# A four-layer graph network kernel: some one-hot groups made on ScalarE, the evacuation ahead of the first blanks, and weight loads in chunk 1

**Profile.** One profiled execution on the slowest core, in us unless ns is written; L12 is line 12 of the kernel. 1 busy time (PEld: TensorE's weight loads), 2 busy tenths in 40 slices (PEclk: granted clock), 3 DMA queues, 4 the chain that ended last, 5 costly groups with the idle time before them and its releaser, 6 DMA issues.

```text
span 3995.3 us, 83936 instructions
## 1 busy us (share of the span) xinstructions
PE 3087.5 (77%) x26848; PEld 1830.6 (46%) x26848; DVE 3138.9 (79%) x6059; ACT 1776.8 (44%) x4120; POOL 2245.8 (56%) x2221
## 2 busy tenths in 40 slices
PE   0054588787878779999878599999977699999876
PEld 0022344343446644455447345545456355555464
DVE  6597588887888778888878588888877688888775
ACT  4302234444444635555435445555445345554444
POOL 6302437777775037777763137777761167777750
PEclk9996798898989989999999799999989899999987
DMA  7002677777786145555662245556660355556640
GB/s 208 16 0 71 226 252 243 236 248 247 255 276 232 33 136 183 174 181 192 202 225 80 66 153 180 171 184 198 209 228 18 108 177 184 172 190 204 207 162 33
DMA packets 237971, 675.66 MB, mean 169 GB/s; under 512 B 83870, under 2 KB 101002, under 8 KB 234826
## 3 DMA queue, kind: packets, MB, share of 16 engines
q1 hardware_dynamic: 126673, 426.42, 32.2%
q0 software_dynamic: 78400, 192.26, 15.7%
q10 hardware_dynamic: 32618, 54.15, 3.9%
HBM read 523.47 MB, written 153.60 MB: 169 GB/s over the span
## 4 chain that ended last, share of the span: by engine, by line
PE 24%; issue 23%; DVE 20%; POOL 13%; DMA 11%; ACT 5%; ACTq 3%; DVEq 1%; POOLq 0%; SPq 0%
PE bank L1867 11%; POOL rows L926 10%; DMA rows<-table,lists 9%; PE bank L1855 5%; PE bank L1952 3%; DVE scr L1434 3%; DVE scr L1423 2%; DVE accL L1502 2%; POOL accL L882 1%; PE bank L1937 1%; DVE accL L1498 1%; DVE RE L1213 1%; DVE scr L1421 1%; POOL accL L969 1%; DMA accL<-in_dst,scr 1%
## 5 line engine op out<-in xcount | busy, mean ns | idle before, releaser
L926 POOL DMA_INDIRECT rows<-table,lists x1828 | 1860.2, 1018 | 887.3 <-issue 508.2
L1867 PE MATMUL bank<-RE,split 125*64 125x482 bf16 x15600 | 1781.5, 379 | 245.0 <-ACT scr L631 239.7
L1867 PEld LDWEIGHTS bank<-RE,split 125*64 125x64 bf16 x15600 | 912.9, 113 | 1012.7 <-ACT scr L631 261.9
L648 ACT ACTIVATE bank<-bank 128x964 f32<-128x964 f32 (+1 forms) x676 | 625.8, 926 | 1120.8 <-DVE scr L1423 802.9
L1855 PE MATMUL bank<-RE,split 127*64 127x482 bf16 x7800 | 922.3, 373 | 188.9 <-DVE scr L1432 93.5
L1423 DVE TENSOR_TENSOR scr<-scr,bank 128x964 f32<-128x964 f32 x624 | 693.5, 1111 | 165.1 <-PE bank L1855 149.4
L667 ACT ACTIVATE split<-rows,masks 128x128 f32<-128x128 f32 x1828 | 596.5, 390 | 484.9 <-DMA rows<-table,lists 300.7
L1855 PEld LDWEIGHTS bank<-RE,split 127*64 127x64 bf16 x7800 | 444.3, 111 | 576.8 <-DVE scr L1434 112.0
L1434 DVE TENSOR_TENSOR scr<-scr,bank 128x964 f32<-128x964 f32 x624 | 692.3, 1109 | 6.6 <-ACT bank L648 4.0
L1497 DVE TENSOR_TENSOR accL<-accL,rows 128x192 f32<-128x192 f32 (+2 forms) x664 | 225.4, 339 | 251.1 <-DMA rows<-table,lists 248.1
L1502 DVE TENSOR_TENSOR accL<-accL,split 128x384 f32<-128x384 f32 (+2 forms) x664 | 345.3, 520 | 6.0 <-ACT split L667 4.8
(11 more groups left out here) (292 smaller groups left out, 2658.5 us busy)
## 6 DMA issues: line engine op xcount, KB each, us to landing
RE<-ohd SPq DMA_DIRECT2D x395, 602.5 KB
RE<-by_chunk SPq DMA_DIRECT2D x130, 602.5 KB
ohd<-RE SPq DMA_DIRECT2D x130, 602.5 KB, 4.2
rows<-table,lists POOLq DMA_INDIRECT x1828
left<-accL POOLq DMA_DIRECT2D x20, 1280.0 KB
dense_d<-scr ACTq DMA_DIRECT2D x104, 241.0 KB
split<-dense_d ACTq DMA_DIRECT2D x16, 625.0 KB, 6.2
table<-accL SPq DMA_DIRECT2D x18, 448.0 KB
```

Of the source, the lines that this page charges most:

```text
L648: nc.scalar.activation(got, got, ACT.Abs).then_inc(S["g_abs"], 1)
L926: nc.gpsimd.indirect_dma_start(ring[:, b * GC + k, :], None, table, bass.IndirectOffsetOnAxis(ap=lists[:, c:c + 1], axis=0)).then_inc(col_ ...
L1867: ins = nc.tensor.matmul(SB[h * D:(h + 1) * D, 0:CH], split[0:NP, k, q, h * D:(h + 1) * D], columns_of(k, NP), start=k == 0 and q == 0, st ...
```

**Starting point.**

| | us |
|---|---|
| median of 3 runs (3982.54 to 3998.06) | 3985.97 |
| the profiled execution | 3997.34 |
| its span, first to last instruction | 3995.3 |
| TensorE busy in it | 3087.5 (77%) |
| VectorE busy | 3138.9 (79%) |
| ScalarE busy | 1776.8 (44%) |
| GpSimd busy | 2245.8 (56%) |

**Reference program.**

```
h = maximum(layernorm(x), 0)                  # 6250 nodes x 64
for i in range(4):                            # four PNA layers
    msg = concat([h[src], h[dst]]) @ WM + bM  # 206250 edges, sorted by dst
    s, mean, std, var = segment sums of msg and msg*msg over dst
    mx, mn = segment_max(msg, dst), segment_min(msg, dst)
    agg = concat([mean, mx, mn, std, var, s])
    hu = concat([h, agg, agg * amp, agg * att]) @ WU + bU   # amp, att from the degree
    hm = leaky_relu(batchnorm(hu / sqrt(n)) @ Wmix + bmix, 0.01)
    h = relu(batchnorm(hm + h)) + h
return x + h
```

**Patch.** Six things:

1. **ScalarE makes three of ten one-hot groups** (g % 10 in 2, 5, 8) in chunks 1 to 12 of layer 0: Abs(steady * v - answers), then Relu(1 - that), both over 128 x 2410 in bf16, the second waiting for the first. `steady` is 0 and `unanswered` 0 in the row that is always one. VectorE skips these groups. Two semaphores now count groups (`cmp`, `cmp_a`), and `made(c, g)` names the one to wait for.
2. **`evacuate(c - 1)` stands ahead of the first `turn_blanks`** of chunk c, in all layers.
3. **`load_weights` goes out in 13 parts**, one after the blanks of each quad of chunk 1, instead of in one piece ahead of the first blanks of a layer.
4. **FIRST_SPAN** is (80, 630) instead of (100, 622).
5. **The bound** is begun earlier: `tall` ahead of the first split parts, `bound_down` ahead of the first sums, `row_of_falls` between the parts; `bound_up` uses bank 3 instead of bank 1, and the first products no longer wait for `raise_v`, the second do.
6. SyncE's own wait on `cmp` ahead of a fetch is gone; the store ahead of it waits for the group two earlier.

```diff
+BY_ACT = (2, 5, 8)
-FIRST_SPAN = (100, 622)
+FIRST_SPAN = (80, 630)
...
-                if not isinstance(c, int) or c * GROUPS + g >= 2:
-                    wait(sp, "cmp", c * GROUPS + g - 1)
                 sp.dma_start(VB[slot], numbers[ds(c * GROUPS + g, 1), :].to_broadcast([P, GB])).then_inc(vb_ld[slot], 16)
...
+            def keep(c, g):
+                b = g % STREAM
+                wait(sp, *made(c, g))
+                sp.dma_start(ohd[ds(c * GROUPS + g, 1), :, :].rearrange("o p n -> (o p) n"), BK[b]).then_inc(oh_st[b], 16)
...
+                def compare(g):
+                    b, n = g % STREAM, g // GROUPS - 1
+                    act.wait_ge(vb_ld[g % 2], 16 * (g // 2 + 1))
+                    act.wait_ge(S["dense_done"], g - STREAM + 2)
+                    act.wait_ge(oh_st[b], 16 * (g // STREAM))
+                    nc.scalar.activation(BK[b], VB[g % 2], ACT.Abs, bias=unanswered, scale=steady).then_inc(S["cmp_a"], 1)
+                    done = 2 * (n * len(BY_ACT) + BY_ACT.index(g % GROUPS))
+                    act.wait_ge(S["cmp_a"], done + 1)
+                    nc.scalar.activation(BK[b], BK[b], ACT.Relu, bias=oneh, scale=-1.0).then_inc(S["cmp_a"], 1)
...
-                load_weights(l)
...
+                        if c > 0 and i == 0:
+                            evacuate(c - 1)
                         turn_blanks(c, i)
                         if c == 0 and i >= QUADS - 3:
                             clear_sums(i - QUADS + 3)
                         if c > 0 and i == 0:
-                            evacuate(c - 1)
                             cross_halves(c - 1)
...
+                        if c == 1:
+                            load_weights(i)
...
+                        if span is FIRST_SPAN:
+                            for g in range(GROUPS, NCH * GROUPS):
+                                if g % GROUPS in BY_ACT and max(0, g * RING - 12) // TILES == c and max(0, g * RING - 12) % TILES // QUAD == i:
+                                    compare(g)
...
-                                    compare(compared[0])
+                                    if compared[0] < GROUPS or compared[0] % GROUPS in BY_DVE:
+                                        compare(compared[0])
```

More of the change, by code:

```diff
@@ L64 @@
 MOST, TABLE_STORES = 112, BATCHES + 1
+BY_ACT = (2, 5, 8)
+BY_DVE = [g for g in range(GROUPS) if g not in BY_ACT]
 BLOCK_BITS = -(1 << 23) + 0xFF80
@@ L244, in build @@
         (c_nmu, c_std, c_rstd, c_scale, c_bias, c_zb, c_sum, c_sq, c_about, c_off, c_slope, c_var, c_shift_u, c_shift_o,
-         tiny, epsc, oneh, kb, answers, none, least, most, always, lower, height) = (col[:, k:k + 1] for k in range(25))
+         tiny, epsc, oneh, kb, answers, none, least, most, always, lower, height, unanswered, steady) = (col[:, k:k + 1] for k in range(27))
         n_all, n_quart = float(FC), FC / 4
@@ L420, in chained, with made @@
             return step
+        def made(c, g):
+            if isinstance(c, int) and c == 0:
+                return "cmp", g + 1
+            if g in BY_ACT:
+                return "cmp_a", (c - 1) * (2 * len(BY_ACT)) + (2 * BY_ACT.index(g) + 2)
+            return "cmp", (c - 1) * len(BY_DVE) + (GROUPS + BY_DVE.index(g) + 1)
         NG = len(COL_GROUPS)
@@ L1390, in parts @@
                         step(ins)
+                        if m == 0 and some == (1,):
+                            row_of_falls()
                         for a in some:
@@ L1848, in products @@
                         if first and i == 0:
+                            wait(pe, "raise_st", l * 16 + 16)
+                        if first and i == 1:
                             wait(pe, "raise_v", (l + 1) * RAISING)
-                            wait(pe, "raise_st", l * 16 + 16)
                         wait_at(pe, "g_used", n + i + (1 if i < QRING else 2 if i < QUADS - 1 else -8))
```

74 lines of the change are left out of this document (40 added, 34 removed).

**After the run.** Faster: a run takes 3.4% less time than it did.

The changed kernel takes 3854.16 us (median of four runs, 3844.49 to 3857.79) where the kernel before takes 3988.34 on the same chip: a ratio of 0.9657, 95% interval 0.9631 to 0.9684. It is 134 us faster by medians. The profiled executions lie 144.5 apart: 3997.34 before, 3852.66 after, with spans of 3995.3 and 3850.8.

A forecast was written before the change was run, and what follows sets the result against it. It took the bound to change by stretch, with GpSimd's gathers pacing the columns of layers 1 to 3; 71 + 45 + 15 + 21 = 152 us off 3997.3 gave 3845, or 3834 on the median, range 3765 to 3895.

The forecast's parts named there:

- The weight loads: Start of each layer: first blanks no longer wait for 25 weight transfers; 71 us for layers 1 to 3.
- The start of the columns in layer 0: Layer 0: gathers resume at 497 instead of 542.0; 45 us, 24.4 from weight loads and 20.5 from the new FIRST_SPAN.
- The column stretch of layer 0: Layer 0's 444 gathers: 10 us from fewer VectorE compares, 5 from less ring waiting; 15 us (0 to 40).
- ScalarE's groups: Layer 0, chunks 1 to 12: two passes of 4.3 us a group, hidden by 1 to 2 us; VectorE's 33 uncounted.
- the sentence on SyncE: Layer 0: queued behind a ScalarE group are its store, the numbers' load two groups on, and both of the next; unpriced.
- the sign of being wrong: VectorE's waits for RE<-by_chunk, or TensorE's for the Relu pass, of more than 1 us a group.
- SyncE's order holds the numbers back: Rival: a ScalarE group's store some 5 us later delays the load behind it; up to 72 us, 3906; chance 0.09.
- The evacuation: Chunk boundaries: earlier evacuation gains 7 us a layer in layers 1 to 3, 21 in all; 0 in layer 0.
- The bound: Start of each layer: beginning it earlier gains nothing, since first blanks then wait for ScalarE's own split parts.
- Boundaries in full: Rival: TensorE sets the pace in layers 1 to 3, 123 us more, 3711, half 3770; chance in full or half 0.12.
- The start held by another thing: Rival: table stores or VectorE's split parts hold the blanks; 71 and 24 fall to a third, 3897; chance 0.07.
- Exposed passes: Rival, slower than before: ScalarE reaches its passes late, 6.3 us a group, 227 in all, 4076; chance 0.04.

The follow-up runs named there:

- early fetch: The changed kernel with SyncE loading the numbers of group g + 2 before storing group g, after only the first pass for ScalarE groups: 3833.86 us, ratio 0.961.
- groups 3, 5, 8: The early fetch kernel with ScalarE making groups 3, 5 and 8 instead of 2, 5 and 8: 3826.67 us, ratio 0.9592.

**Why the prediction was right, and where it was not.**

The forecast was 3834 in 3765 to 3895, the measured 3854. Faster as nearly sure holds, and the likeliest case is 20 us off. Of these, 7.5 are the sum's: 152 against the 144.5 between the profiled executions. The other 13 come from the step to the median: the sum took over the 11.4 by which the profiled execution of before lay above its median, and that of after lies 1.5 below its own.

That the sum came so close is in part luck, since its terms miss in opposite directions. Layer 0 gave 34.4 where 45 + 15 = 60 were forecast; layers 1 to 3 gave 107.6 where 71 + 21 = 92 were; 2.5 lie behind the last node part.

**The weight loads** (71 for layers 1 to 3). Right in place and size. The blanks follow the split parts at once and TensorE's wait is 2.46, both as written. From the node part to the resume the three layers gained 24.5, 28.7 and 26.2, 79 in all; the run with the loads put back gives 63.6 for them alone. Most of the difference is the evacuation at the chunk boundary ahead of the resume, whose undoing cost 1.6, 5.6 and 5.0 there; 3 us are left. One part of the term did not come: the 2 us a layer for first matmuls at half speed. After the short wait of 2.46 the first twelve again take 2.62, at a granted clock of 0.50 as before, the lower of the two levels. With the evacuation put back, layer 1 goes from the first blanks to the resume in 56.67 us, where it took 56.70 before.

**The start of the columns in layer 0** (45). 40.9; resumed at 501.1 for 497. The blanks came at 406.9, not 405.5: the six stores ahead of them began 1.3 earlier and took 16.81 where they had taken 12.71, and the last store took 1.6 for 3.1. Chunk 1's first sums started at 462.1 for 460.3, and the 36 steps took 39.0 for 36.9. The start was right, but what it credited to the end was not: the run with the old span lost none of the 20.9. The step assumed that the gathers set the pace of layer 0 as they do in the others, and there they don't. And the later end of the span, which it put at nothing, "still covered" by the dense part, cost some 7.5 us, since the node part came 16.2 behind the last copy of bank 7 instead of 8.7.

**The column stretch of layer 0** (15, between 0 and 40). This is the step that failed. The stretch grew from 676.5 to 680.9, outside its bounds. Its two halves went apart. The compares' part was right in kind and too small: the mean gather fell to 469.30 / 444 = 1.057 (1.07 or 1.08 was forecast), and the compares that left are worth some 25 us of gathers, not 15. But GpSimd never had the use of it, since waits for the ring grew from 32 to 53 instead of falling by 5. Two things raised them: the numbers that VectorE waits for, and the wider spacing, which was to lower them. The columns are handed out by steps of the dense part, so 28 more steps hold the gathers up where the dense part is slower than they are.

**ScalarE's groups** (hidden by 1 to 2 us). As to TensorE nearly right: a pass lasts 2.38 and 2.30 for 2.16, and TensorE waited for the second pass 18.6 us over 36 groups, half a us a group. But the sentence on SyncE that ends that step was a list without a price. The wait is 79.4 / 36 = 2.2 us a group, over the 1 us that the prediction named as the sign of being wrong, and the 53 us of ring waiting are over its 32. So of the rivals, *SyncE's order holds the numbers back* is the one that came, beside the forecast and not instead of it: its mechanism in full, at 26 us by the early fetch's node part and 20 in the whole time, where its worst case had 72. It had been given 0.09. With that one cost taken away the number forecast for layer 0 is met, 60 at the node part and 60.7 shown, but not by its terms: the dense part begins 25.5 earlier and is 44.8 shorter, and 9.6 are lost at the end. The 33 us that VectorE saves, counted as nothing, belonged to a part that sets the pace in layer 0. The step should have taken the queue into the sum: a load with 13 us to go, of which 6.3 and 5 are spoken for, has 2 us of slack, and the one shown above took 7.1 from its issue to the compare.

**The evacuation** (7 a layer in layers 1 to 3). The mechanism is right, a part of 38 to 48 us reaching the end because the gathers are late next; its size was too small, by a factor of two if it is undone: that costs 7.4, 21.3 and 17.9 a layer. Between kernel before and after, the stretches of these layers shrank by 10.4, 7.3 and 10.0, a mean of 9.2, near the 7. These two readings of the same thing differ, since in the kernel before the stretches were 601.9, 595.4 and 595.3, and with the weights spread and the evacuation behind the blanks they are 597.1, 604.2 and 598.0. That spreading the weights makes the old evacuation place dearer is a guess; no run tells it apart. In layer 0 its gain of 0 was right: 12 waits of 6.0 us are left.

**The bound** (nothing). Right.

**The other rivals.** *Boundaries in full*: TensorE's waits were nearly all removed, 50.2 to 10.7, and 123 us more did not come. *The start held by another thing*: no; in layers 1 to 3 the first blanks are within 0.5 us of the split parts. *Exposed passes*: it needed 4.2 us a group on the path; SyncE's delay and the waits of TensorE for the pass are 2.2 and 0.5, not all of it on the path.

Two things stay open. The single undoings add up to less than the whole: weights 77, evacuation 49, the bound 0, the span -10, ScalarE's groups -16 in the spans make about 100 of 144.5. What is missing lies in layer 0: its node part comes 34.4 earlier than before, while undoing the parts alone moves it by 13.6, 3.0, -7.4, -22.2 and -4.1, -17 in all. The -7.4 is the end of the span for the most part. Where VectorE waits for numbers anyway, a later start or a later step costs less, which would explain more of it; the parts were not undone in pairs, nor was the order of before, with SyncE's own wait, run by itself. And layers differ by up to 7 us between kernels that are the same there (layer 3 of the early fetch, layer 0 with groups 3, 5, 8), which I can't put down to anything.

**What to carry to other kernels.**

Work moved to a less busy engine must be followed into every queue that handles its product: here the slower engine's group reached a queue that works in order, and what it held up there was the input of the engine that the move was to relieve. Put loads for the future ahead of stores of the present in such a queue, and let the load wait only for what it overwrites. And a gain at the start of a stretch counts only as long as the same engine ends it: in layer 0 20.9 us of earlier gathers bought 2 at most, in layers 1 to 3 earlier starts of 16.9, 19.2 and 20.5 us bought 14.1, 11.3 and 8.5. Look at the end of such a span as well: eight steps more there cost some 7.5 us, because the work behind the last column starts later.

**What the runs showed of the hardware.**

A VectorE compare (tensor_scalar, 128 x 2410 in bf16, 0.91 us) lengthens the indirect gathers that GpSimd issues beside it, by 0.30 to 0.41 us a compare when the gathers are counted one by one, by 0.75 when two kernels are subtracted. A single pair can be seen above: the gather at 663.57, into which the compare at 663.98 falls, lasts 1.42, where one with nothing beside it lasts 0.94. The Trainium skill (SBUF — State Buffer, "Who interferes with whom") has this rule: a tensor_scalar in a two-port mode and GpSimd lock each other out of the shared port pair for the whole of an instruction. The trace agrees in kind. It does not show the whole 0.91 lost: the pair above loses 0.48.

ScalarE's passes over 2410 columns last 2.38 us with scale and bias read from a column and 2.30 us with a fixed scale:

```profile
L660 ACT ACTIVATE RE<-RE,col x36: 2379/2384/2399, 456.8 to 1175.0; 128x2410 bf16<-128x2410 bf16 x36
L663 ACT ACTIVATE RE<-RE,col x36: 2302/2304/2307, 459.3 to 1177.4; 128x2410 bf16<-128x2410 bf16 x36
```

The prediction had 2.16 by extending the blanks' two sizes. By the Trainium skill (ScalarE: Activation LUTs, "What ACT_TABLE_LOAD costs", 186 ns with immediates, some 93 ns for each column operand, 0.833 ns an element) an estimate is 0.186 + 0.093 + 2.007 = 2.29 us for one column operand and 2.38 for two, and the trace agrees within 1%.
